# The constant-tile products of a fused token-mixing, attention and expert kernel with 64 columns in place of 128

## The diff under test

The constant-tile product multiplies by the first 64 columns of the tile in place of all 128. Its weights (128 x 128), the number of such products and their places in the order stay as they are, as does all other work.

```diff
             def keep_busy(n):
                 for _ in range(n):
-                    nc.tensor.matmul(D[1][:, 0:P], ones[:, :], ones[:, :], start=True, stop=True)
+                    nc.tensor.matmul(D[1][:, 0:P // 2], ones[:, :], ones[:, 0:P // 2], start=True, stop=True)
```

## What the kernel has to compute

```python
x = _layernorm(x + attn_block(x))     # block 1: token mixing with a decayed running sum
x = _layernorm(x + ffn_block(x))      # block 2: attention and 8 experts

# block 1
xn = layernorm(x, gamma, beta)
k, v, r = xn @ Wk.T, xn @ Wv.T, xn @ Wr.T
kv = k * v
csum = cumsum(kv * sigmoid(time_decay) ** t, axis=1)      # shifted by one token
out = (sigmoid(r) * (tf * kv + td * shifted)) @ Wo.T

# block 2: s, b, h = x.shape = (2, 1024, 128), so attention is causal over s = 2; 16 heads of 8
hn = layernorm(x, ln1_w, ln1_b)
q, k, v = split(hn @ in_proj_w.T + in_proj_b)
x1 = x + softmax_attention(q, k, v) @ out_proj_w.T + out_proj_b
hn2 = layernorm(x1, ln2_w, ln2_b)
gates = top-2 of softmax(hn2 @ router_w.T)                # 8 experts
hmid = gelu(einsum('th,ehf->tef', hn2, w1))
y = einsum('tef,efh->th', hmid * gates[:, :, None], w2)
return x1 + y
```

## The kernel as it stood

| | |
|---|---|
| time, median of 3 runs | 171.21 us (170.64 to 171.35) |
| the profiled execution's own time | 171.29 us |
| its span | 169.6 us |
| TensorE matmuls busy | 162.7 us, 96% of the span |
| VectorE busy | 131.2 us, 77% |
| ScalarE busy | 88.9 us, 52% |
| GpSimd busy | 50.6 us, 30% |
| records of the constant-tile products (L456) | 188, 25.4 us busy, first start 1.0 us, last start 31.9 us |
| mean granted TensorE clock | 0.99 |

### Profiler output for the unedited kernel

How to read it: one execution, slowest core, us unless ns; L and a number is a source line. 1 busy time by engine, 2 the same in 40 slices (tenths; PEclk the granted TensorE clock), 3 DMA queues, 4 the chain that set the end, 5 groups by cost and what they waited for, 6 DMA issues and landing times.

```text
span 169.6 us, 4275 instructions
## 1 busy us (share of the span) xinstructions
PE 162.7 (96%) x1353; PEld 160.0 (94%) x1353; DVE 131.2 (77%) x583; ACT 88.9 (52%) x249; POOL 50.6 (30%) x85
## 2 busy tenths in 40 slices
PE   7999999999999999999999999999999999999970
PEld 7999999899999999999999999999999999999960
DVE  2766759599998898798888987997679887876452
ACT  3232660394586557635864676478543854364510
POOL 6330623350452604416214053062013511301001
PEclk9999999999999999999999999999999999999996
DMA  3439910000000000000110001000000011000101
GB/s 84 103 85 323 259 34 4 0 0 0 4 4 0 6 0 0 6 0 0 31 37 2 0 0 35 0 0 23 14 2 0 4 33 31 4 0 0 31 4 31
DMA packets 8437, 5.06 MB, mean 30 GB/s; under 512 B 1624, under 2 KB 7904, under 8 KB 8416
## 3 DMA queue, kind: packets, MB, share of 16 engines
q1 hardware_dynamic: 8352, 4.79, 10.2%
q0 software_dynamic: 64, 0.00, 0.0%
HBM read 3.74 MB, written 1.05 MB: 28 GB/s over the span
## 4 chain that ended last, share of the span: by engine, by line
PE 61%; DVE 1%; POOLq 0%; issue 0%; DVEq 0%
PE D L596 28%; PE Z L582 7%; PE Z L583 7%; PE Z L584 7%; PE KR L452 4%; PE AT L452 3%; PE QK L452 2%; PE TV L452 1%; PE AT L449 1%; PE QK L449 1%; DVE res L898 1%; POOLq L37 0%; PE TV L449 0%; DVE stats L632 0%; DVE res L647 0%
## 5 line engine op out<-in xcount | busy, mean ns | idle before, releaser
L596 PE MATMUL D<-w_sb,hid 128*128 128x128 f32 x512 | 67.5, 276 | 0.0
L413 ACT ACTIVATE hid<-Z 128x256 f32<-128x256 f32 x128 | 46.3, 383 | 39.3 <-PE Z L584 39.0
L596 PEld LDWEIGHTS D<-w_sb,hid 128*128 128x128 f32 x512 | 62.1, 192 | 0.0
L898 DVE SCALAR_TENSOR_TENSOR res<-D,gates,res 128x128 f32<-128x128 f32 x128 | 38.8, 345 | 12.4 <-PE D L596 11.5
L582 PE MATMUL Z<-x_hi,w_hi 128*128 128x256 f32 x128 | 42.1, 329 | 0.0
L244 POOL TENSOR_TENSOR rstd<-var_eps,neg_half 128x2 f32<-128x2 f32 (+1 forms) x32 | 25.9, 809 | 39.8 <-DVE var_eps L642 38.9
L583 PE MATMUL Z<-x_lo,w_hi 128*128 128x256 f32 x128 | 36.0, 281 | 0.0
L584 PE MATMUL Z<-x_hi,w_lo 128*128 128x256 f32 x128 | 35.9, 281 | 0.0
L456 PE MATMUL D<-ones 128*128 128x128 f32 x188 | 25.4, 293 | 1.0 <-POOL ones L209 1.0
L456 PEld LDWEIGHTS D<-ones 128*128 128x128 f32 x188 | 24.3, 208 | 1.1 <-POOL ones L209 1.0
L582 PEld LDWEIGHTS Z<-x_hi,w_hi 128*128 128x128 f32 x128 | 24.3, 190 | 0.4 <-issue 0.2
(11 more groups left out here) (105 smaller groups left out, 218.5 us busy)
## 6 DMA issues: line engine op xcount, KB each, us to landing
x_rows<-in_L_attn_x SPq DMA_DIRECT2D x8, 128.0 KB, 4.8
w_sb<-in_L_ffn_w SPq DMA_DIRECT2D x1, 1024.0 KB, 7.3
out<-res SPq DMA_DIRECT2D x8, 128.0 KB, 1.8
att_w<-in_L_ffn_in_proj_w SPq DMA_DIRECT2D x1, 192.0 KB
mix_w<-in_L_attn_Wk SPq DMA_DIRECT2D x1, 64.0 KB, 2.2
mix_w<-in_L_attn_Wv SPq DMA_DIRECT2D x1, 64.0 KB, 2.4
mix_w<-in_L_attn_Wr SPq DMA_DIRECT2D x1, 64.0 KB, 2.3
mix_w<-in_L_attn_Wo SPq DMA_DIRECT2D x1, 64.0 KB, 2.3
```

Of the source, the lines that this page charges most:

```text
L413: nc.scalar.activation(hid[:, k % HG, t, 0:width], Z[t][:, 0:width], ACT.Gelu).then_inc(hid_set, 1)
L596: last = nc.tensor.matmul(D[k % 2][:, b * P:(b + 1) * P], hid[:, k % HG, t, b * P:(b + 1) * P], w2_sb[:, e, t, :], start=(t == 0), stop=(t ...
L898: last = dve.scalar_tensor_tensor(out=res[:, c, b, :], in0=D[k % 2][:, n * P:(n + 1) * P], scalar=gates[:, c, b, e:e + 1], in1=res[:, c, b ...
```

## A guess before measuring

TensorE, filled by constant-tile products, was taken to bind the first 32 us. The sum was written as 171.2 - 2.4 - 0.5 + 0.6 = 168.7 us; the prediction was 168.8 us, range 166.8 to 173.5.

## On the chip

New time over old: 1.0239, so slower.

The changed kernel takes 175.2 us (median; 174.98 to 175.59), beside 171.28 us for the kernel before: a ratio of 1.0239 with a 95% interval of 1.0208 to 1.0271, so it is 3.9 us slower. The profiled execution's span is 173.5 us against 169.6 us, also 3.9 us more.

The account below looks back on a forecast made before the run.

Parts of the forecast that it names:

- A 64-column filler is cheaper, 0.095 to 0.10 us: Constant-tile products on TensorE: spacing falls from 0.112 us to 0.095 to 0.10 us, saving 2.4 us over 160 records behind the opening.
- Slack between inputs ready and products begun: First 32 us: real products wait behind fillers although their inputs are ready, so shorter fillers move the real work forward.
- The shift is kept behind 32 us, where TensorE is full: Behind 32 us: TensorE is full to the end, so time gained before then should be kept.
- The opening shrinks too, capped near 0.5 us: Opening 28 records, 0.196 us apart: they shrink too, but mix weights and xn rows cap the saving near 0.5 us.
- A VectorE or ScalarE chain becomes binding, 0.6 us: Place left open ("somewhere"): a DVE or ACT chain becomes binding and costs perhaps 0.6 us.
- The strongest way to the other side: the clock rises later or falls back, near 174 us: Up to 32 us: less dense TensorE work runs 50 to 80 records slowly, 4 to 6 us more; slower given 0.24.
- A third case: the spacing hardly moves, and the time stays at 171 us: Filler records: the weight load alone costs almost 0.11 us, so the time stays at 171 us; same given 0.14.

## Review

### Why the prediction was wrong

I forecast 168.8 us, faster, and the kernel became 3.9 us slower (175.2 against 171.3 us).

**The main cause.** TensorE's clock rises about 9 us later. With all constant-tile products (the fillers) at 64 columns, the first full-clock entry in the trace's record of the granted clock lies at 14.94 us; with 128 columns it lies at 5.80 us. In between everything on TensorE, real work included, runs at half speed: the untouched key, gate and value products and weight transposes behind the second filler stretch took 3.66 us in place of 1.83 us, and TensorE reached the router's transpose 4.32 us later.

Four other kernels single this out. With the fillers of the opening alone at 64 columns the kernel took 172.9 us against 170.8 us, 2.1 us more. With all fillers but those of the opening at 64 columns it took 170.7 us, so the rest of the loss needs the thin opening too. With the opening at 64 columns and twice as long it took 179.0 us: 56 thin records filled TensorE for 12 us and the clock did not rise within them. With every filler replaced by two of half the weight columns and half the moving columns, as many columns flowed in a microsecond as at first, and the clock rose at 3.95 us. So 64 columns every 0.214 us from the start did not bring the higher level in 12 us, and 128 columns in the same time did, whether as one product or as two. That last kernel still took 173.9 us, since its fillers cost more at the higher level and at their borders with real products.

The Trainium skill, page "TensorE: Matmul & The Clock Gate", section "The HAM clock gate", says that the engine starts throttled and activity releases it, and these traces agree, as each begins at the lower level and rises after 2.9 to 15.7 us of products. The same section of the Trainium skill counts the release in time of sustained matmul activity and not in products. Here 12.0 us of gapless thin products did not release the clock, and the measurement decides.

**"A 64-column filler is cheaper, 0.095 to 0.10 us."** Wrong, and this step set the sign of the forecast. Inside a stretch at the higher level a record costs 0.112 us with 64 moving columns as with 128, and at the lower level 0.213 us with either. The moving columns are hidden behind the load of 128 weight columns, which every record does anew: with 64 weight columns the spacing fell to 0.058 us. So the 2.4 us of savings that I counted in the 160 records behind the opening were 0.34 us, from the first interval of each stretch, and the kernel with just these records at 64 columns showed no gain in time (ratio 0.9995, 0.9982 to 1.0009). The Trainium skill, page "TensorE: Matmul & The Clock Gate", section "LDWEIGHTS (loading the stationary operand)", says that a load's time goes by the number of weight columns; the fall from 0.112 to 0.058 us for half the weight columns agrees.

How I came to the wrong figure can be shown: I divided the 0.37 us of the four 8-column records of the router product by four and took 0.093 us for the floor. They are not evenly spaced. Here are the first three and the last three of such a group in the kernel before, with the loads of its weights:

```profile
33.59 0.40 PE L452 MATMUL AT<-rout_wT,hn2T 128*128 128x8 f32 x3
```
```profile
33.62 0.48 PE L452 MATMUL AT<-rout_wT,hn2T 128*128 128x8 f32 x3
```
```profile
33.38 0.63 PEld L452 LDWEIGHTS AT<-rout_wT,hn2T 128*128 128x128 f32 x4
```

The second record starts 0.03 us behind the first; the other three intervals are 0.112 us each, the very floor of the 128-column records. The loads of the group begin at 33.38 us, 0.21 us ahead of its first product, while a longer product still runs. That the second load is done by then and lets its product follow at once is my reading. Four records behind a longer product are no steady state.

**"Slack between inputs ready and products begun."** The slack was there, 1.6 us at the last stretch (rows written by 30.01 us, products begun at 31.59 us), but as the fillers hardly got shorter, almost none of it was used.

**"The shift is kept behind 32 us, where TensorE is full."** Right, with the other sign: 3.98 us of delay at the first xn turn of chunk 2 (35.57 against 31.59 us) and 3.9 us at the end.

**"The opening shrinks too, capped near 0.5 us."** Wrong: it grew by 0.54 us, as all 28 records ran at the low level. The 0.196 us that I took for the spacing of the lower level was a mean over both: in the kernel before the records are 0.213 us apart up to 5.80 us and 0.112 us behind it.

**"A VectorE or ScalarE chain becomes binding, 0.6 us."** It did not. TensorE's one wait for such a step in the head, for the transposed xn rows of chunk 2 from ScalarE, took 0.26 us against 0.21 us before:

```profile
32.62 1.13 PE L452 MATMUL KR<-xnT,mix_wT 128*128 128x256 f32 x4 [0.21 <-ACT xnT L314]
36.61 1.13 PE L452 MATMUL KR<-xnT,mix_wT 128*128 128x256 f32 x4 [0.26 <-ACT xnT L314]
```

(The first line is of the kernel before, the second of the changed one.)

**The sum.** 171.2 - 2.4 - 0.5 + 0.6 is 168.9 us and not 168.7 us; this changes nothing in the outcome.

**"The strongest way to the other side: the clock rises later or falls back, near 174 us."** The first half is what happened, at 1.2 us more than I gave it. The second half did not: in the traces the clock stayed up through stretches of 22 and 46 thin records at the higher level. I gave it too small a chance, since I weighed it against a saving that I had not secured.

**"A third case: the spacing hardly moves, and the time stays at 171 us."** The spacing did stay, at 0.112 us, and with the opening left at 128 columns so did the time (170.7 us). With the opening thin it did not, because of the clock.

### What to carry to other kernels

Products that are there to bring TensorE's clock up deserve a look at how many columns they stream in a microsecond, above all in the opening; being back to back was not enough here (64 columns every 0.214 us for 12 us). In float32 with 128 weight columns, cutting the moving columns from 128 to 64 gave next to no time back at either clock level, since the reload of the weights set the pace. To shorten such a filler stretch, fewer products are the thing to try, which no run here did, with an eye on what the opening does to the rise. Take a record's price from the starts in a long uniform stretch, not from a short group behind another kind of product.

### What the runs showed of the hardware

- A float32 matmul record with 128 weight columns is 0.112 us behind its predecessor at the higher clock level and 0.213 us at the lower one, with 64 or with 128 moving columns. With 64 weight columns and 64 moving ones it is 0.058 us at the higher level and 0.107 us at the lower one.
- The first entry of the granted clock in a trace's record, always at full clock, in us from the start of the span (the first filler starts at 1.05 us in each); one trace of each kernel:

| kernel | first entry | fillers of the opening |
|---|---|---|
| before | 5.80 | 28 records of 128 columns |
| all but the opening at 64 columns | 6.48 | 28 of 128 |
| two of 64 x 64 for each | 3.95 | 56 of 64, at half the spacing |
| opening at 64 columns | 11.49 | 28 of 64 |
| all at 64 columns (the changed kernel) | 14.94 | 28 of 64 |
| opening at 64 columns, twice as long | 16.73 | 56 of 64 |

- Ahead of that entry the profile's rows print a granted clock of 1.00, as from 5 to 15 us of the changed kernel, though untouched products took twice as long there as before (3.66 against 1.83 us). The mean granted clock misses the loss as well: 0.996 in the changed kernel and 0.990 before, where it counts a low stretch from 166.2 us on, behind the last product. For the start of a run, the spacing of equal records says more:

```profile
5.00:10.00 5.00, 5.00 (x26) 5.00 (x25) 3.35 (x13) 1.06 (x2) 0.70 (x1) 1.00 0.38 81
10.00:15.00 5.00, 5.00 (x18) 4.02 (x17) 0.75 (x4) 0.66 (x3) 0.21 (x1) 1.00 0.71 217
15.00:20.00 5.00, 5.00 (x45) 4.98 (x46) 3.28 (x9) 0.92 (x3) 1.20 (x2) 1.00 1.05 298
```

  (The changed kernel in stretches of 5 us: busy us and records of PE, PEld, DVE, ACT and POOL, granted clock, DMA share, GB/s. 18 records in one stretch and 45 in the next, at the same printed clock; six of the 18 have 256 columns, which take longer at either level, 0.455 us each here and 0.216 us at the higher one.)
- At the higher level, 64-column records every 0.112 us did not bring the clock down in 5.1 us in the traces kept; at the lower level, 64-column records every 0.214 us did not bring it up in 12 us.
